# Part of the cosine layer's reciprocals moved from ScalarE to VectorE

**Profile.** How to read it: one execution, slowest core, us unless ns; L and a number is a source line. 1 busy time by engine, 2 the same in 40 slices (tenths; PEclk the granted TensorE clock), 3 DMA queues, 4 the chain that set the end, 5 groups by cost and what they waited for, 6 DMA issues and landing times. The chain is left out here.

```text
span 5409.7 us, 89943 instructions
## 1 busy us (share of the span) xinstructions
PE 5029.6 (93%) x36012; PEld 2985.2 (55%) x36012; DVE 4120.7 (76%) x7049; ACT 4605.9 (85%) x4883; POOL 92.8 (2%) x144
## 2 busy tenths in 40 slices
PE   6889999999879999999988999999997899999997
PEld 5546666654554665665455466665545546666543
DVE  5887778776788777877688877777768887777765
ACT  6888888889988788888998878888899887888888
POOL 0000000000000000000000000000000000000000
PEclk9999999999989999999998999999999999999999
DMA  5200000001410000000151000000015000000000
GB/s 55 23 1 1 1 1 1 1 1 16 48 16 1 1 1 1 1 1 1 16 53 11 1 1 1 1 1 1 1 18 56 7 1 1 1 1 1 1 1 9
DMA packets 55390, 48.50 MB, mean 9 GB/s; under 512 B 38208, under 2 KB 38592, under 8 KB 54976
## 3 DMA queue, kind: packets, MB, share of 16 engines
q0 software_dynamic: 18432, 33.56, 7.2%
q1 hardware_dynamic: 36544, 9.18, 0.8%
HBM read 139.20 MB, written 4.19 MB: 27 GB/s over the span
## 5 line engine op out<-in xcount | busy, mean ns | idle before, releaser
L1006 DVE COPY turned<-ps 128x512 f32<-128x512 f32 x1792 | 1138.4, 685 | 694.0 <-PE ps L777 692.7
L777 PEld LDWEIGHTS ps<-ident,probs 128*128 128x128 f32 x10240 | 1123.0, 143 | 621.3 <-issue 389.4
L777 PE MATMUL ps<-ident,probs 128*128 128x128 f32 x10240 | 1309.3, 282 | 137.5 <-ACT probs L890 125.6
L881 ACT ACTIVATE probs<-ps,head_bias 128x1024 f32<-128x1024 f32 x1024 | 1137.0, 1111 | 341.3 <-PE ps L751 331.4
L890 ACT ACTIVATE probs<-probs,lowest 128x2048 f32<-128x2048 f32 x640 | 1285.7, 2009 | 7.6 <-DVE lowest L984 7.4
L791 PE MATMUL ps<-turned,nodes 128*64 128x256 f32 x10240 | 1251.5, 387 | 2.5 <-ACT folded_in L911 2.5
L751 PE MATMUL ps<-feat_t,query 64*128 64x512 f32 x4096 | 1025.5, 615 | 3.5 <-DVE lowest L1280 2.1
L791 PEld LDWEIGHTS ps<-turned,nodes 128*64 128x64 f32 x10240 | 684.5, 137 | 392.6 <-issue 114.9
L994 DVE CUSTOM_DVE_ANT_0 probs<-probs,mask,lowest 128x1024 f32<-128x1024 f32 x512 | 657.7, 1285 | 75.4 <-DVE lowest L994 1.5
L994 DVE CUSTOM_DVE_ANT_0 probs<-probs,mask 128x1024 f32<-128x1024 f32 x512 | 622.6, 1216 | 5.3 <-ACT probs L881 5.3
L751 PEld LDWEIGHTS ps<-feat_t,query 64*128 64x128 f32 x4096 | 371.4, 188 | 437.3 <-issue 417.3
(11 more groups left out here) (145 smaller groups left out, 3839.1 us busy)
## 6 DMA issues: line engine op xcount, KB each, us to landing
adj_in<-in_adj POOLq DMA_DIRECT2D x128, 256.0 KB, 5.1
nodes<-in_x SPq DMA_DIRECT2D x8, 512.0 KB, 5.0
out<-tmp_a SPq DMA_DIRECT2D x8, 512.0 KB, 3.8
wv_sb<-in_wv SPq DMA_DIRECT2D x2, 64.0 KB, 2.2
probs<-in_wq_t SPq DMA_DIRECT2D x2, 64.0 KB, 2.3
probs<-in_wk_t SPq DMA_DIRECT2D x2, 64.0 KB, 2.5
probs<-in_bv SPq DMA_DIRECT2D x1, 128.0 KB, 3.2
w_sb<-in_w SPq DMA_DIRECT2D x2, 32.0 KB, 2.1
```

The lines of the kernel that those rows point to most:

```text
L777: mm = pe.transpose(ps[:, at + u * P:at + (u + 1) * P], probs[:, r.slot(n), j * P:(j + 1) * P], ident[:])
L881: act.activation(probs[:, r.slot(n), cols], ps[:, S0 + hf * HALF:S0 + (hf + 1) * HALF], ACT.Prelu, bias=head_bias[:, s, t, head:head + 1], ...
L1006: dve.tensor_copy(turned[:, p % 2, j0:j0 + size, (n % 2) * P:(n % 2 + 1) * P], ps[:, at:at + size * P].rearrange("p (a b) -> p a b", a=siz ...
```

**Timings so far.**

| | before |
|---|---|
| median of 3 runs (lowest to highest) | 5416.24 us (5411.53 to 5416.48) |
| the profiled execution | 5411.53 us, span 5409.7 us |
| PE busy | 5029.6 us (93%) |
| PE weight loads busy | 2985.2 us (55%) |
| ACT (ScalarE) busy | 4605.9 us (85%) |
| DVE (VectorE) busy | 4120.7 us (76%) |

**Reference program.**

```python
x = _layernorm(x + _L3_gnn_ref(x, adj, beta, bias), axis=-1)

def _L3_gnn_ref(x, adj, beta, bias):
    norm2 = jnp.linalg.norm(x, ord=2, axis=2, keepdims=True)
    dots = jnp.einsum('bnd,bmd->bnm', x, x)
    denom = jnp.einsum('bni,bmi->bnm', norm2, norm2) + bias
    cos = beta * (dots / denom)
    mask = (1.0 - adj.astype(x.dtype)) * -1000000000.0
    P = jax.nn.softmax(cos + mask, axis=1)
    return jnp.einsum('bnm,bmd->bnd', P, x)
```

**Change tried.** In the tiles 8, 13, 20, 25 and 30 of the 32, ScalarE makes Ln and Exp for the first 1024 columns only. For the other 1024 columns VectorE first writes norm*norm + bias into `folded_in`, a buffer of 128x1024 that the attention layer uses, and then takes its reciprocal there in four portions of 256 columns. The portions stand at the ends of the four steps that begin with `BEGUN[n]`, after `normalize`; the tile is multiplied in the step behind them. Every use of the buffer waits until the use before has ended.

```diff
--- before.py
+++ after.py
@@ -1056,6 +1056,12 @@
             return lead, run, tail
 
         c_highest = sem("c_highest")
+        c_sized = sem("c_sized")
+        c_inverse = sem("c_inverse")
+        BEGUN = {8: 3, 13: 8, 20: 15, 25: 20, 30: 25}
+        ORDER = tuple(BEGUN)
+        PIECES = 4
+        inverse = folded_in[:, :]
         c_edges = sem("c_edges")
         c_leaky = sem("c_leaky")
         c_ln = sem("c_ln")
@@ -1211,10 +1217,11 @@
                     for u in range(4, 8):
                         act.wait_ge(*out_by_unit[r.k0 + s, u])
                     act.wait_ge(normed, r.q * 2 + s + 1)
-                act.activation(dst, query[:, s, :], ACT.Ln, bias=cos_cols[:, 1:2],
+                cols = slice(0, HALF if n in BEGUN else N)
+                act.activation(dst[:, cols], query[:, s, cols], ACT.Ln, bias=cos_cols[:, 1:2],
                                scale=norms[:, s, t:t + 1]).then_inc(c_ln, 1)
                 act.wait_ge(c_ln, r.l0 + n + 1)
-                act.activation(dst, dst, ACT.Exp, scale=-1.0).then_inc(c_recip, 1)
+                act.activation(dst[:, cols], dst[:, cols], ACT.Exp, scale=-1.0).then_inc(c_recip, 1)
 
             def exp(n):
                 act.wait_ge(*((c_highest, r.l0 + n + 1) if cosine else (c_used, r.used(n, 1))))
@@ -1295,8 +1302,33 @@
                 dve.wait_ge(c_edges, r.e0 + n * 2 + hf + 1)
                 at = r.bank(n, hf)
                 cols = slice(hf * HALF, (hf + 1) * HALF)
-                dve.tensor_tensor_reduce(probs_t[:, n % GROUP, cols], ps[:, at:at + HALF], r.recip(n)[:, cols],
+                factor = r.recip(n)[:, cols]
+                if hf == 1 and n in BEGUN:
+                    dve.wait_ge(c_inverse, (r.q * len(ORDER) + ORDER.index(n) + 1) * PIECES)
+                    factor = inverse
+                dve.tensor_tensor_reduce(probs_t[:, n % GROUP, cols], ps[:, at:at + HALF], factor,
                                          GROW, first, ALU.mult, ALU.max, lowest[:, n % 2, hf:hf + 1]).then_inc(c_used, 1)
+
+            def invert(n):
+
+                for i, m in enumerate(ORDER):
+                    s, t = m // T, m % T
+                    piece = n - BEGUN[m]
+                    if not 0 <= piece < PIECES:
+                        continue
+                    if piece == 0:
+                        if i > 0:
+                            dve.wait_ge(c_used, r.used(ORDER[i - 1], 1))
+                        else:
+                            dve.wait_ge(r_folded, r.rows_before // FOLD)
+                        dve.wait_ge(normed, r.q * 2 + s + 1)
+                        for u in (6, 7):
+                            dve.wait_ge(*out_by_unit[r.k0 + s, u])
+                        dve.tensor_scalar(inverse, query[:, s, HALF:N], norms[:, s, t:t + 1], cos_cols[:, 1:2],
+                                          ALU.mult, ALU.add).then_inc(c_sized, 1)
+                        dve.wait_ge(c_sized, r.q * len(ORDER) + i + 1)
+                    cols = slice(piece * HALF // PIECES, (piece + 1) * HALF // PIECES)
+                    dve.reciprocal(inverse[:, cols], inverse[:, cols]).then_inc(c_inverse, 1)
 
             def less_highest(n):
 
@@ -1330,6 +1362,8 @@
                     normalize(n)
                     if n == 1:
                         tail_before(0)
+                    if cosine:
+                        invert(n)
                     r.side(side_vector, dve, n, 1)
                 if not cosine:
                     lead_next(0)
```

**Predicted.** The prediction took ScalarE to set the cosine stage's pace, TensorE following closely. Of 38 us saved if ScalarE alone counted, it kept 17 us: 5416 - 17 = 5399 us, range 5382 to 5416.

**Outcome.** The kernel needs nearly the same time, 0.2% more.

The kernel with the change took 5425.89 us (median; 5423.83 to 5430.47), the kernel before 5416.11 in the same series: 9.8 us slower, a ratio of 1.002 with a 95% interval of 1.0013 to 1.0028. The forecast was 5399 us with a range of 5382 to 5416.

What follows compares the result with a forecast made beforehand.

Steps and rivals of the forecast that it cites:

- The step that failed: Cosine stage, steps with side work: VectorE runs up to a few us ahead of ScalarE's next need, absorbing most of a portion.
- VectorE's mean idle time in two stretches of 30 us: Cosine stage: VectorE free for 6.48 us of 30, about 1.3 us per tile, in the first stretch, 11.75 in the second.
- about half of 38 us: All 20 changed tiles: 38 us saved if ScalarE alone counted; somewhat under half, 17 us, was kept.
- forecast 1.5 to 2.1: VectorE in the changed tiles: estimated us for a reciprocal portion of 256 columns, at about 6 ns per column.
- about 8: VectorE per changed tile: some 8 us for the portions, with about 1 us of scaling in the first one.
- not 1.9: ScalarE per changed tile: halving passes of 2.08 and 1.91 us saves about 1.04 + 0.87 = 1.9 us.
- the larger loss: Cosine stage: where TensorE is already full, at 30.00 us in the first stretch, ScalarE's saved time turns into a wait.
- The other side: Steps with portions and side work: late VectorE holds up TensorE and ScalarE over 2 us per changed tile, about 5424 us; slower 0.11.

**Why the prediction was wrong.**

**The main cause.** The change made the kernel 9.8 us slower because VectorE's portions for two of the five tiles, 8 and 13, stand in steps in which VectorE has side work to do and too little lead over ScalarE to take them in. With only these two tiles shared the kernel was 14.8 us slower than before; with the change less these two it was 10.7 us faster. In the trace VectorE takes its instructions one after another without idle time there, and a portion of 1.75 us in front of the next tile's multiplications delays them. VectorE's own work is 3.2 us per tile; with 1.3 to 1.9 us of layer norm and operand copies and 1.75 to 2.56 us of the shared reciprocals, a tile took it up to 6.9 us, where ScalarE's pace is 5.91. By tile 11 of the second stage ScalarE was 5.16 us later than before. At tile 11 TensorE waits for VectorE's scaled identity and ScalarE for TensorE, so there VectorE's lateness is passed on: TensorE's wait grows from 3.84 to 6.14 us, ScalarE's from 3.12 to 6.54.

**The step that failed** was that VectorE runs up to a few us ahead of ScalarE's next need, so that most of a portion is absorbed. The lead is the time from VectorE's maximum of a tile to ScalarE's exponential that uses it. In the kernel before, in the second stage, the lead where the first portions went was nil at tile 4 (ScalarE waits 0.19 us for the maximum there), 1.3 to 1.4 us at tiles 5 and 6, and 2.3 at tile 7: a backlog of 6.6 us of side work ahead of tile 3 (the end of the layer before) had just used it up, and VectorE needed the following tiles to rebuild it. It was 3.0 us at tile 10 and nil again at tile 11. Portions and scaling put 2.56 us in front of tile 5 and 1.75 in front of each of the tiles 6, 7 and 8, together more than was there. The exponential of tile 4, and the maximum and the exponential of tile 7, in the kernel before:

```profile
2552.18 2.00 ACT L1221 ACTIVATE turned<-turned,lowest 128x2048 f32<-128x2048 f32 x1 [0.19 <-DVE lowest L1304]
...
2567.86 0.15 DVE L1304 TENSOR_SCALAR lowest<-lowest 128x1 f32<-128x1 f32 x1
...
2570.29 1.98 ACT L1221 ACTIVATE turned<-turned,lowest 128x2048 f32<-128x2048 f32 x1
```

The forecast read no lead from the trace; it had VectorE's mean idle time in two stretches of 30 us, and a lead of up to 3 us is there only at some tiles. It should have been read tile by tile.

**The savings and the costs don't add.** The forecast took about half of 38 us as lost to waits and set nothing against it. ScalarE's halved passes alone made the kernel 25.5 us faster, VectorE's portions alone 23.6 us slower, the change, which has both, 9.8 us slower, not 1.9 us faster. Here the saving on one engine and the delay on the one it waits for did not cancel: ScalarE finished tile 8's halved passes 1.70 us sooner and then waited 2.17 us for VectorE. Over the run its waits for VectorE's maximum and last multiplication grew by 45 us, against 34 us saved.

**The sizes were right.** A portion took 1.75 us (forecast 1.5 to 2.1), all of a tile's work on VectorE 7.8 us (about 8). A tile saved 1.70 us on ScalarE, not 1.9, since Ln on half the columns took 1.23 us and not 1.04. (The 1.04 us came from a pass of another function, a square in the layer norm.)

**TensorE was not the larger loss.** The forecast read ScalarE as the pace, with TensorE (30.00 of 30 us, the fuller of the two) close behind, and gave up over half of the saving, mostly to waits for TensorE. With the portions left out the kernel was 25.5 us faster, three quarters of the 34 us saved, and ScalarE kept 7.36 of 8.5 us up to tile 30 of the second stage. In the last tiles of three of the four stages TensorE also makes the next layer's operands and needs 5.67 us per tile, and ScalarE's first pass of the next layer then waits for VectorE's last multiplication, which waits for TensorE; but 25 us later most of that is made up (of 7.36 us saved, 4.86 are left at tile 31 and 6.50 at the later place).

**A saving can also go behind the stage.** Two tiles shared in steps with little side work gained about 9.5 us in the four cosine stages of the recorded execution, and still the kernel was not measurably faster (5414.42 us against 5415.54, ratio 0.9989 to 1.0007). In that execution some 7.5 us went in the layer behind the first three stages, at three places where the granted TensorE clock was 0.71 to 0.95 and in the kernel before 1.00. The reverse occurred too: of the 10.7 us that the change without tiles 8 and 13 gained, about 2.5 came from a higher clock at tile 11 (0.79 and 0.80 against 0.64). So single differences of a few us between these kernels are in part the clock's; the 15.9 us between two tiles shared in busy and in quiet steps, and the 25.5 us between the kernels with tiles 8 and 13 alone and with the other three alone, are well beyond that.

**The other side was named rightly and given too little weight.** The forecast's strongest way to a slower time was that VectorE falls behind in the steps with both portions and side work, at 5424 us, with a chance of 0.11. That is what happened, but from about 5 us at the first two shared tiles of each stage and not 2 us at each of the five. That 5424 lies so near the measured 5425.89 us is in part luck.

**What to carry to other kernels.**

Before moving work to an engine with idle time, read its lead at each place where the work will stand: the time between its result and the instruction that needs it. A busy share, even of a 30 us stretch, hides that the lead is nil after a backlog and in front of a wait that all engines share. To see what a change in one stage is worth, follow one instruction's start past the end of the stage: some waits at the last tiles are made up behind it, and some of a saving can go later, where the granted clock differs.

**What the runs showed of the hardware.**

VectorE's reciprocal took 1747 ns for 256 columns in float32, 6.8 ns per column, where its multiply and maximum took 1220 ns for 1024, 1.2 ns per column, and the scaling in SBUF 814 ns for 1024, 0.8 ns. The Trainium skill, "VectorE: DVE Perf Modes", section "First, the fixed hardware budget", says that the reciprocal is an iterative divide with a repeat count of 8; it states no duration. The 6 to 9 times longer time per column in this trace fits an iterative operation; that the repeats are its cause no run here shows.

Halving ScalarE's columns did not halve a pass: Ln fell from 2080 to 1227 ns and Exp from 1911 to 1057, 0.85 us each. If the time grows evenly with the columns, about 0.37 us of Ln and 0.20 us of Exp do not depend on them; this is an estimate from two lengths.

TensorE's 16 transposing matmuls of 128x128 in float32 took 1.97 us at a granted clock of 1.00, and 3.33 us in a stretch of 10 us whose mean was 0.83.
